# Norming the second graph's rows straight behind the first, with x loaded ahead of the adjacencies, at the start of an attention stage

## The chip, the cores and the metric

One core of one Trainium2 chip runs the whole program. The metric is the device time of one execution in microseconds; a kernel is timed in several runs, and the median counts. The rows below come from one profiled execution, whose times count from its first instruction.

## The reference, cut to what matters

x has the shape (16, 512, 128): 16 graphs of 512 nodes with 128 features; adj is (16, 512, 512), int32. Four layers follow each other, each of the form x = x + layer(layernorm(x)): a graph attention, a mixture of experts, a relational graph convolution, and a second mixture of experts. The change is in the attention alone, of which these lines matter:

```python
m = jnp.mean(x, axis=axis, keepdims=True)
v = jnp.var(x, axis=axis, keepdims=True)
return (x - m) / jnp.sqrt(v + eps)
...
allowed = (adj > 0) | (jnp.swapaxes(adj, 1, 2) > 0) | eye
qkv = x @ Wqkv.T + bqkv
...
scores = jnp.einsum('bhqd,bhkd->bhqk', q * scale, k)
scores = jnp.where(allowed[:, None], scores, -jnp.inf)
attn = jax.nn.softmax(scores, axis=-1)
ctx = jnp.einsum('bhqk,bhkd->bhqd', attn, v)
```

## The kernel before, in words

**Units and iterations.** In `attend` the 16 graphs are cut into 32 units of 4 heads each (graph b has units 2b and 2b + 1). All engines walk through the same iterations, `it` from -5 to 31, each with four steps `kt`. In iteration `it` TensorE makes the final scores of unit `it` (`by_key`, the mask products, `values`), and the first scores of unit `it + 2` (`by_query`), from which VectorE takes the row maxima (`maximum`). So the first score product of the stage is that of unit 0 in iteration -2, and the dense attention (`by_key` of unit 0) begins with iteration 0.

**Preparing a graph.** Graph b is prepared in two iterations: `first_of(it) == b` in the one (graph 0 in iteration -5, graph 1 in iteration -3, graph 2 in iteration -1), `second_of(it) == b` in the next. In the first, the adjacencies are turned on TensorE (`adj_turned`, 8 transposes of 128x128 for each of two halves) and so is the normed x (`x_turned`, 4 transposes). In the second come the projections to q, k and v, which ScalarE and VectorE split into a high and a low part (`high`, `low`); SyncE stores the parts to `qk_d` (`store_parts`, 6 DMAs) and loads them from there by units (`load_unit`, 4 DMAs, into `a_qs` and `a_ks`). Before TensorE reads a unit, all four of its loads must have landed (`unit_in`).

**norm(b).** It is split over two engines. VectorE waits for x in `x_in` and makes the mean and the variance (4 BATCH_NORM_STATS2, 4 BATCH_NORM_AGGREGATE, into `a_mv`). GpSimd takes the inverse root with a Newton step and scales x into `a_xn` (8 instructions, L328 to L341). When `xn_ready` counts it, TensorE may turn it and SyncE may store it.

**adjacencies.** `load_adj(b)` brings 1 MB of int32 into one of two buffers. `clamp(b)` makes bf16 of it: for graphs 0 and 1 on VectorE (L512), from graph 2 on on GpSimd (L297). `mask(b)` adds the turned adjacencies (VectorE for graphs 0 and 1, L518 and L520; GpSimd from graph 2 on, L313 and L315). `look(b)` on VectorE (L507) takes a maximum over them for a later layer.

**GpSimd's other work.** It also splits the expert weights of the later layers into high and low parts, one pack for each b: `load_pack` (a DMA from GpSimd's own queue), `split` (2 instructions, 3 DMAs).

**Queues.** Each engine works through its program in the order in which it is written, and waits on semaphores. VectorE's order ahead of the iterations is: two memsets, norm(0), clamp(0), memsets of `a_va` and `a_kinds`, clamp(1), two memsets. In iteration -5 come mask(0) and look(0), in iteration -4 low(0), in iteration -3 norm(1), mask(1) and look(1). GpSimd's order is norm(0), load_pack(0), a memset of `a_nothing`, and then for each b: norm(b) if b > 0, mask(b) from b = 2 on, clamp(b + 2), load_pack(b + 1), split(b). SyncE's order is that of the first lines of the diff, and then by iterations load_unit, shift, store_ctx, store_rows and store_parts; `store_rows(b)` waits for `xn_ready`, stores `xn`, loads x(b + 3), waits for clamp(b), loads adj(b + 2), waits for the turned adjacencies and stores them.

Of the kernel before, what the change touches and what calls it, by code (L numbers as in the profile page):

```python
# [87 lines left out]
def bcast_rows(ap, n):  # L88

    return ap.partition_broadcast(n)  # L90
# [14 lines left out]
WAYS = 3  # L105


def first_of(it):

    b, late = divmod(it + LEAD, 2)  # L110
    return b if late == 0 and 0 <= b < B else None
# [25 lines left out]
def attend(nc, x, adj, wqkv, bqkv, identf, identb, xn_d, qk_d, adjT_d, ctx_d, many, packs):  # L137
# [3 lines left out]
    with ExitStack() as c:  # L141
# [69 lines left out]
        with nc.Block() as block:  # L211
            @block.sync
            def _(sp):
                def load_adj(b):
                    sp.dma_start(adj_i[:, b % 2], adj[b].rearrange("(t p) m -> p t m", p=P)).then_inc(adj_in[b % 2], 16)

                def load_x(b):
                    sp.dma_start(x_raw[:, b % WAYS], x[b].rearrange("(t p) d -> p t d", p=P)).then_inc(x_in[b % WAYS], 16)

                def store_rows(b):  # L220
                    sp.wait_ge(xn_ready, b + 1)
                    sp.dma_start(xn_d[b].rearrange("(t p) d -> p t d", p=P), xn[:, b % 2]).then_inc(xn_out[b % 2], 16)
                    if b + WAYS < B:
                        load_x(b + WAYS)
                    if b + 2 < B:
                        sp.wait_ge(adj_cast, b + 1)
                        load_adj(b + 2)
                    sp.wait_ge(adjT_sb, 2 * b + 2)
                    sp.dma_start(adjT_d[b], adjT[:, b % 2]).then_inc(adjT_out[b % 2], 16)

                def store_parts(b):
                    for side, order in enumerate(((0, 0, 1), (0, 1, 0))):
                        sp.wait_ge(parts_ready, 2 * b + side + 1)
                        for n, part in enumerate(order):
                            sp.dma_start(qk_d[b, side, n].rearrange("d h n -> (d h) n"), parts[:, b % 2, side, part].bitcast(F32)).then_inc(parts_out[b % 2], 16)

                def load_unit(u):
                    b, g = divmod(u, GROUPS)
                    k = u % AHEAD
                    sp.wait_ge(parts_out[b % 2], 96 * (b // 2 + 1))  # L240
                    if u >= AHEAD:
                        sp.wait_ge(s2_ps, TILES * (u - AHEAD + 1))
                    else:
                        sp.wait_ge(ones, k + 1)
                    for side, into in enumerate((qs[k], ks[k])):
                        src = qk_d[b, side].rearrange("s d h n -> (s d) h n")
                        for half in range(2):
                            sp.dma_start(into[half * HALF:half * HALF + SCORE].bitcast(F32),
                                         src[:, g * GH + half:(g + 1) * GH:2]).then_inc(unit_in[k], 16)

                def shift(u):
                    k = u % AHEAD
                    sp.wait_ge(nmx_ready, u + 1)
                    for half in range(2):
                        mine = slice(half * TILES // 2, (half + 1) * TILES // 2)
                        row = qs[k][half * HALF + SCORE:half * HALF + SCORE + 1]
                        sp.dma_start(row.bitcast(F32).rearrange("o h n -> o (h n)"), nmx[mine, u % 2].bitcast(F32)).then_inc(shift_in[k], 16)

                def store_ctx(u):
                    sp.wait_ge(ctx_sb, u + 1)  # L260
                    sp.dma_start(ctx_d[u], ctx[:, u % 2]).then_inc(ctx_out[u % 2], 16)

                load_adj(0)
                load_x(0)
                sp.dma_start(wT[:], wqkv).then_inc(weights_in, 16)
                sp.dma_start(bqk[:], bqkv[0:2 * D].rearrange("(a p) -> p a", p=P), allow_slow_non_contiguous=True).then_inc(weights_in, 16)
                sp.dma_start(bv[:], bcast_rows(bqkv[2 * D:3 * D], P)).then_inc(weights_in, 16)
                load_adj(1)
                for b in range(1, WAYS):
                    load_x(b)  # L270
                for it in range(FIRST, UNITS):
                    if 0 <= it + 3 < UNITS:
                        load_unit(it + 3)
                    if 0 <= it + 1 < UNITS:
                        shift(it + 1)
                    if it >= 1:
                        store_ctx(it - 1)
                    if first_of(it) is not None:
                        store_rows(first_of(it))
                    if second_of(it) is not None:  # L280
                        store_parts(second_of(it))
                store_ctx(UNITS - 1)
                for k in range(2):
                    sp.wait_ge(ctx_out[k], 16 * (UNITS // 2))
                    sp.wait_ge(xn_out[k], 16 * PAIRS)
                    sp.wait_ge(adjT_out[k], 16 * PAIRS)

            @block.gpsimd
            def _(pool):
# [13 lines left out]
                def load_pack(n):  # L303
                    given, _, hc, wide_ = pack_of(n)
                    nc.gpsimd.dma_start(w_raw[:, n % 2, 0:wide_ + hc + 1], given).then_inc(w_came[n % 2], 16)
# [37 lines left out]
                def split(n):  # L343
# [17 lines left out]
                nc.gpsimd.affine_select(out=eye_less[:], in_=eye_less[:], compare_op=ALU.not_equal, fill=-1.0,  # L361
                                        base=0, pattern=[[-1, P]], channel_multiplier=1).then_inc(pool_consts, 1)
                norm(0)
                load_pack(0)
                nc.gpsimd.memset(nothing[:], 0.0).then_inc(pool_consts, 1)
                pool.wait_ge(pool_consts, 5)
                for b in range(B):
                    if b > 0:
                        norm(b)
                    if b >= 2:  # L370
                        mask(b)
                    if b + 2 < B:
                        clamp(b + 2)
                    if b + 1 < B:
                        pool.wait_ge(w_gone, 48 * b)
                        load_pack(b + 1)
                    split(b)
# [82 lines left out]
            def _(dve):  # L460
# [15 lines left out]
                def norm(b):  # L476
                    h, n = b % 2, 7 * b
                    dve.wait_ge(x_in[b % WAYS], 16 * (b // WAYS + 1))
                    if b >= 2:
                        dve.wait_ge(xn_ready, b - 1)  # L480
                    if b >= 1:
                        dve.wait_ge(var_ready, b)
                    for t in range(NT):
                        nc.vector.bn_stats(stats[:, t], x_raw[:, b % WAYS, t]).then_inc(ln_own, 1)
                    dve.wait_ge(ln_own, n + 4)
                    for t in range(NT):
                        nc.vector.bn_aggr(mv[:, h, t], stats[:, t]).then_inc(*((var_ready, 1) if t == NT - 1 else (ln_own, 1)))  # L487
# [21 lines left out]
                def clamp(b):  # L509

                    dve.wait_ge(adj_in[b % 2], 16)
                    nc.vector.tensor_scalar(adj_b[:, b % 2], adj_i[:, b % 2], 0.0, 5.0, ALU.max, ALU.min).then_inc(adj_cast, 1)  # L512
# [10 lines left out]
                    nc.vector.memset(ks[k][:].bitcast(F32), 1.0).then_inc(ones, 1)  # L523
                norm(0)
                clamp(0)
                nc.vector.memset(va[:], 0.0).then_inc(cleared, 1)
                dve.wait_ge(cleared, 1)
                nc.vector.memset(va[:, :, :, :, HD:HD + 1], 1.0).then_inc(cleared, 1)
# [7 lines left out]
                for it in range(FIRST, UNITS):  # L536
                    for kt in range(NT):
                        u = it + 2
                        if 0 <= u < UNITS:
                            maximum(u, kt * GH)  # L540
                        if kt == 0 and second_of(it - 1) is not None:
                            values_in(second_of(it - 1), s1[bank["work", it - 1, 3]])
                        if kt >= 2 and second_of(it) is not None:
                            low(second_of(it), kt - 2, s1[bank["work", it, kt - 1]])
                        if 0 <= u < UNITS:
                            for hh in range(1, GH):
                                maximum(u, kt * GH + hh)
                        if kt == 0 and first_of(it) is not None and first_of(it) > 0:
                            norm(first_of(it))
                        if kt == 2 and first_of(it) in (0, 1):  # L550
                            mask(first_of(it))
                        if kt == 3 and first_of(it) is not None:
                            look(first_of(it))
# [1707 lines left out]
```

## Time and profile before

| | |
|---|---|
| median of 3 runs | 1665.52 us (1659.76 to 1669.05) |
| the profiled execution | 1662.6 us |
| its span, first to last instruction | 1660.8 us |
| its mean granted TensorE clock | 0.921 of full |
| TensorE matmuls busy | 1394.5 us (84%) |
| VectorE busy | 1169.4 us (70%) |
| ScalarE busy | 1032.0 us (62%) |
| GpSimd busy | 987.7 us (59%) |

In the profile PE is TensorE's matrix part and PEld its weight load, DVE is VectorE, ACT ScalarE, POOL GpSimd, and SPq SyncE's queue, which issues DMAs. A busy share is an average over the whole span, and the stages of this kernel have different limits; so the stage around the change has to be read by itself. Line numbers (L629) are those of the kernel printed above. The tiles of the attention stage have names with a_ in front.

### The profile page before, as it was taken

Reading aid. Unit: us, or ns where it says so; the run is one execution under the profiler, and the core shown is the slowest. Engines: PE = TensorE matmul, PEld = TensorE weight load, DVE = VectorE, ACT = ScalarE, POOL = GpSimd, SP = SyncE. Lnnn points to the kernel's source line nnn. Section 1 sums busy time; section 2 is a strip of 40 time slices with the busy share of each in tenths; the row PEclk is TensorE's granted clock in tenths of the full one; section 3 lists DMA queues with packets and bytes.
Section 4 is the critical chain, followed back from the end, with each engine's and each line's share of the span. In section 5 each row is a group of like instructions: output and inputs, shape, how many; then the busy total and the mean of one; then the engine's idle time right before and its main releaser. Section 6 shows DMA issues by size and latency. Waiting matters only on the chain. (4 is left out here: it accounts for less than half of the span.)

```text
span 1660.8 us, 30270 instructions
## 1 busy us (share of the span) xinstructions
PE 1394.5 (84%) x8621; PEld 849.5 (51%) x8621; DVE 1169.4 (70%) x4062; ACT 1032.0 (62%) x2014; POOL 987.7 (59%) x931
## 2 busy tenths in 40 slices
PE   2899999999999967999967778629998599999940
PEld 1334343434334325777755555416766477777730
DVE  5777777777777715899977777616877577777736
ACT  2267776677677644777736555517766187777734
POOL 5665666866764004277767777732777746666650
PEclk7599999999999987999969999959999699999975
DMA  6756676777865224244137666433442466666619
GB/s 209 216 166 210 185 213 189 217 228 212 222 195 175 52 76 134 92 118 123 45 122 229 202 202 203 144 117 116 150 140 63 178 225 230 234 233 235 233 51 295
DMA packets 180267, 285.65 MB, mean 172 GB/s; under 512 B 23077, under 2 KB 98601, under 8 KB 175145
## 3 DMA queue, kind: packets, MB, share of 16 engines
q1 hardware_dynamic: 154096, 227.23, 45.1%
q0 software_dynamic: 24064, 56.47, 10.2%
q8 instruction: 58, 0.95, 0.3%
q14 instruction: 73, 0.59, 0.1%
q10 hardware_dynamic: 1976, 0.42, 0.1%
HBM read 178.01 MB, written 105.76 MB: 171 GB/s over the span
## 5 line engine op out<-in xcount | busy, mean ns | idle before, releaser
L472 DVE CUSTOM_DVE_ANT_0 a_junk<-a_s,a_nm 128x512 bf16<-128x512 f32 x512 | 333.7, 686 | 144.6 <-PE a_s L576 144.1
L911 POOL DMA_INDIRECT y_d<-e_ys,e_goal x312 | 323.7, 1037 | 157.6 <-issue 80.2
L387 ACT ACTIVATE a_pt<-a_s 128x512 f32<-128x512 f32 x512 | 277.1, 596 | 158.5 <-PE a_s L597 158.0
L973 DVE TENSOR_TENSOR e_h_low<-e_h_full,e_h_high 128x512 fp32r<-128x512 f32 x234 | 162.2, 696 | 63.8 <-ACT e_h_full L1040 63.6
L576 PE MATMUL a_s<-a_ks,a_qs 48*128 48x512 f32 x512 | 192.0, 579 | 9.0 <-DVE a_parts L491 3.1
L1258 POOL DMA_INDIRECT xs_d<-f_xo,f_slot_i x128 | 124.3, 971 | 76.3 <-DVE f_slot_i L1489 41.3
L1794 POOL DMA_INDIRECT xs_d<-g_xo,g_slot_i x128 | 124.8, 975 | 40.1 <-issue 36.4
L607 PE MATMUL a_ps_c<-a_pt,a_va 128*32 128x512 f32 x1024 | 136.5, 604 | 0.0
L597 PE MATMUL a_s<-a_nm,a_eye_less 64*128 64x512 bf16 x512 | 131.5, 391 | 0.9
L586 PE MATMUL a_s<-a_qs,a_ks 49*128 49x512 f32 x512 | 130.6, 506 | 0.0
L586 PEld LDWEIGHTS a_s<-a_qs,a_ks 49*128 49x128 f32 x512 | 48.4, 185 | 138.4 <-ACT a_pt L387 115.6
L297 POOL TENSOR_SCALAR a_adj_b<-a_adj_i 128x2048 bf16<-128x2048 int32 x14 | 99.2, 7084 | 27.0 <-DMA a_adj_i<-adj 26.5
L591 PE MATMUL a_s<-a_nm,a_eye_less 64*128 64x512 bf16 x512 | 101.5, 392 | 0.0
L576 PEld LDWEIGHTS a_s<-a_ks,a_qs 48*128 48x128 f32 x512 | 71.3, 200 | 48.0 <-DVE a_mx L472 37.6
L313 POOL TENSOR_TENSOR a_nm<-a_adj_b,a_adjT 128x2048 bf16<-128x2048 bf16 x14 | 57.1, 4081 | 44.5 <-issue 39.5
L1039 ACT ACTIVATE e_h_high<-g_xw,p_pack 128x512 fp32r<-128x512 f32 x78 | 53.8, 689 | 32.3 <-PE g_xw L1078 32.3
L1580 PE MATMUL f_up<-f_yT,f_w1T 128*128 128x512 f32 x128 | 66.8, 620 | 8.0 <-ACT f_yT L1313 6.9
L1593 PE MATMUL f_down<-f_w2T_c,f_hT 128*128 128x128 f32 x512 | 67.6, 275 | 0.0
L597 PEld LDWEIGHTS a_s<-a_nm,a_eye_less 64*128 64x128 bf16 x512 | 35.3, 94 | 58.4 <-PE a_s L591 44.0
L1593 PEld LDWEIGHTS f_down<-f_w2T_c,f_hT 128*128 128x128 f32 x512 | 62.3, 192 | 0.0
L328 POOL TENSOR_SCALAR a_spread<-a_mv 128x4 f32<-128x4 f32 x16 | 4.6, 285 | 90.7 <-DVE a_mv L487 90.5
L1101 PE MATMUL f_small<-identf,e_yT 128*128 128x128 f32 x156 | 24.7, 282 | 37.9 <-DVE e_ys L989 37.9
(362 smaller groups left out, 3636.6 us busy)
## 6 DMA issues: line engine op xcount, KB each, us to landing
p_pack<-split_d SPq DMA_DIRECT2D x39, 1026.5 KB, 5.5
qk_d<-a_parts SPq DMA_DIRECT2D x96, 256.0 KB, 3.4
e_xs<-xs_d SPq DMA_DIRECT2D x78, 260.0 KB, 4.7
p_pack<-split_d SPq DMA_DIRECT2D x39, 513.5 KB, 3.8
a_adj_i<-adj SPq DMA_DIRECT2D x16, 1024.0 KB, 8.3
a_qs<-qk_d SPq DMA_DIRECT2D x64, 192.0 KB, 4.1
a_ks<-qk_d SPq DMA_DIRECT2D x64, 192.0 KB, 5.1
adjT_d<-a_adjT SPq DMA_DIRECT2D x16, 512.0 KB
```

The costliest lines, as they stand in the source:

```text
L387: nc.scalar.activation(pt[:, m], s2[hh][:], ACT.Exp).then_inc(exp_done, 1)
L472: nc.vector.tensor_tensor_reduce(out=junk[:, n % 4], in0=s1[bank["scores", u, j]][:], in1=mask_of(u // GROUPS)[:, qt], scale=1.0, scalar=- ...
L576: nc.tensor.matmul(take(at)[:], strip(qs[k], hh, SCORE, slice(qt * P, (qt + 1) * P)), strip(ks[k], hh, SCORE, slice(0, N)), start=True, st ...
L586: nc.tensor.matmul(s2[hh][:], strip(ks[k], hh, SCORE + 1, slice(kt * P, (kt + 1) * P)), strip(qs[k], hh, SCORE + 1, slice(0, N)), start=Tr ...
L591: nc.tensor.matmul(s2[hh][:], eye_less[mine], mask_of(u // GROUPS)[mine, kt], start=False, stop=False).then_inc(half_masked, 1)
L597: nc.tensor.matmul(s2[hh][:], eye_less[other], mask_of(u // GROUPS)[other, kt], start=False, stop=True).then_inc(s2_ps, 1)
L607: mm = nc.tensor.matmul(ps_c[32 * hh:32 * hh + 32, :], va[:, b % WAYS, kt, g * GH + hh], pt[:, kt * GH + hh], start=(kt == 0), stop=(kt == ...
L911: g.indirect_dma_start(self.y_d, bass.IndirectOffsetOnAxis(self.goal[:, h, t:t + 1], 0), self.ys[:, h, t], None).then_inc(self.y_out[h], 16)
L973: v.tensor_tensor(self.h_low[:, h, f], self.h_full[:, h, f], self.h_high[:, h, f].bitcast(F32), ALU.subtract).then_inc(self.low_sb, 1)
L1258: nc.gpsimd.indirect_dma_start(xs_d, bass.IndirectOffsetOnAxis(slot_i[:, b % XO, k, t:t + 1], 0), xo[:, b % XO, t], None).then_inc(sent[b ...
L1593: mm = nc.tensor.matmul(ps, hT[:, b % 2, f, at], w2T_c[:, f], start=False, stop=(f == FC - 1))
L1794: nc.gpsimd.indirect_dma_start(xs_d, bass.IndirectOffsetOnAxis(slot_i[:, b % XO, k, t:t + 1], 0), xo[:, b % XO, t], None).then_inc(sent[b ...
```

## The change

On SyncE, x of graph 0 is loaded ahead of adjacency 0, and x of graph 1 behind it, ahead of the weights. On GpSimd and on VectorE norm(1) moves from its place by iterations to the prologue: on GpSimd straight behind norm(0), on VectorE behind norm(0) and clamp(0). Nothing else is changed, and no instruction is added or removed.

```diff
--- before.py
+++ after.py
@@ -260,13 +260,14 @@
                     sp.wait_ge(ctx_sb, u + 1)
                     sp.dma_start(ctx_d[u], ctx[:, u % 2]).then_inc(ctx_out[u % 2], 16)
 
+                load_x(0)
                 load_adj(0)
-                load_x(0)
+                load_x(1)
                 sp.dma_start(wT[:], wqkv).then_inc(weights_in, 16)
                 sp.dma_start(bqk[:], bqkv[0:2 * D].rearrange("(a p) -> p a", p=P), allow_slow_non_contiguous=True).then_inc(weights_in, 16)
                 sp.dma_start(bv[:], bcast_rows(bqkv[2 * D:3 * D], P)).then_inc(weights_in, 16)
                 load_adj(1)
-                for b in range(1, WAYS):
+                for b in range(2, WAYS):
                     load_x(b)
                 for it in range(FIRST, UNITS):
                     if 0 <= it + 3 < UNITS:
@@ -361,11 +362,12 @@
                 nc.gpsimd.affine_select(out=eye_less[:], in_=eye_less[:], compare_op=ALU.not_equal, fill=-1.0,
                                         base=0, pattern=[[-1, P]], channel_multiplier=1).then_inc(pool_consts, 1)
                 norm(0)
+                norm(1)
                 load_pack(0)
                 nc.gpsimd.memset(nothing[:], 0.0).then_inc(pool_consts, 1)
                 pool.wait_ge(pool_consts, 5)
                 for b in range(B):
-                    if b > 0:
+                    if b > 1:
                         norm(b)
                     if b >= 2:
                         mask(b)
@@ -523,6 +525,7 @@
                     nc.vector.memset(ks[k][:].bitcast(F32), 1.0).then_inc(ones, 1)
                 norm(0)
                 clamp(0)
+                norm(1)
                 nc.vector.memset(va[:], 0.0).then_inc(cleared, 1)
                 dve.wait_ge(cleared, 1)
                 nc.vector.memset(va[:, :, :, :, HD:HD + 1], 1.0).then_inc(cleared, 1)
@@ -545,7 +548,7 @@
                         if 0 <= u < UNITS:
                             for hh in range(1, GH):
                                 maximum(u, kt * GH + hh)
-                        if kt == 0 and first_of(it) is not None and first_of(it) > 0:
+                        if kt == 0 and first_of(it) is not None and first_of(it) > 1:
                             norm(first_of(it))
                         if kt == 2 and first_of(it) in (0, 1):
                             mask(first_of(it))
```

## Rows read from the trace of the kernel before

**Rows 1.** The page's head: the span and its instructions.

```profile
span 1660.8 us, 30270 instructions
```

**Rows 2.** Busy us by stretch: PE, PEld, DVE, ACT, POOL; clock, DMA share, GB/s.

```profile
20.00:43.00 23.00, 4.73 (x30) 3.51 (x28) 11.33 (x18) 5.05 (x5) 16.00 (x15) 0.59 0.66 209
43.00:60.00 17.00, 13.71 (x29) 5.92 (x28) 11.62 (x34) 3.85 (x4) 5.76 (x1) 0.50 0.85 255
...
80.00:100.00 20.00, 19.89 (x114) 7.97 (x118) 13.86 (x43) 13.34 (x24) 11.10 (x7) 0.86 0.60 166
120.00:200.00 80.00, 79.76 (x537) 31.84 (x535) 60.35 (x176) 56.89 (x98) 50.71 (x41) 1.00 0.64 195
```

**Rows 3.** TensorE in order of time: start us, us, instructions, idle time before.

```profile
11.46 1.87 PE L621 MATMUL a_s<-identb,a_adj_b 128*128 128x128 bf16 x16 [11.46 <-ACT a_bias L429]
15.85 1.12 PE L629 MATMUL a_s<-identf,a_xn 128*128 128x128 f32 x4 [2.52 <-POOL a_xn L341]
...
24.23 1.87 PE L621 MATMUL a_s<-identb,a_adj_b 128*128 128x128 bf16 x16 [2.26 <-DVE a_parts L491]
42.09 1.12 PE L629 MATMUL a_s<-identf,a_xn 128*128 128x128 f32 x4 [16.00 <-POOL a_xn L341]
43.14 1.53 PE L576 MATMUL a_s<-a_ks,a_qs 48*128 48x512 f32 x3
...
75.13 0.80 PE L586 MATMUL a_s<-a_qs,a_ks 49*128 49x512 f32 x2
```

**Rows 4.** GpSimd in order of time, 10 to 62 us.

```profile
10.28 1.11 POOL L328 TENSOR_SCALAR a_spread<-a_mv 128x4 f32<-128x4 f32 x1 [7.17 <-DVE a_mv L487]
...
16.55 0.96 POOL L365 MEMSET a_nothing<- 128x1024 f32 x1
25.01 7.10 POOL L297 TENSOR_SCALAR a_adj_b<-a_adj_i 128x2048 bf16<-128x2048 int32 x1 [7.50 <-DMA a_adj_i<-adj]
...
37.42 0.22 POOL L328 TENSOR_SCALAR a_spread<-a_mv 128x4 f32<-128x4 f32 x1
...
41.00 1.04 POOL L341 TENSOR_TENSOR a_xn<-a_xn,a_r 128x512 f32<-128x512 f32 x1
54.24 7.08 POOL L297 TENSOR_SCALAR a_adj_b<-a_adj_i 128x2048 bf16<-128x2048 int32 x1 [12.21 <-DMA a_adj_i<-adj]
```

**Rows 5.** The tile a_ks, 28 to 34 us: unit 0's last loads and their landing.

```profile
L248 SPq DMA_DIRECT2D a_ks<-qk_d x2: 427/428/430, 30.8 to 31.3; - x2
...
DMA to landing us min/median/max: 4.3/4.6/5.0
```

**Rows 6.** VectorE in order of time, 8 to 31 us.

```profile
8.90 0.87 DVE L484 BATCH_NORM_STATS2 a_stats<-a_x_raw 128x6 f32<-128x128 f32 x4 [4.24 <-DMA a_x_raw<-x]
...
10.11 1.19 DVE L512 TENSOR_SCALAR a_adj_b<-a_adj_i 128x2048 bf16<-128x2048 int32 x1
...
15.88 2.72 DVE L512 TENSOR_SCALAR a_adj_b<-a_adj_i 128x2048 bf16<-128x2048 int32 x1
...
20.67 1.15 DVE L518 TENSOR_TENSOR a_nm<-a_adj_b,a_adjT 128x2048 bf16<-128x2048 bf16 x1
...
23.34 1.40 DVE L491 SCALAR_TENSOR_TENSOR a_parts<-a_s,a_bias,a_parts 128x512 fp32r<-128x512 f32 x2
...
27.30 3.31 DVE L518 TENSOR_TENSOR a_nm<-a_adj_b,a_adjT 128x2048 bf16<-128x2048 bf16 x1 [0.78 <-ACT a_adjT L406]
```

**Rows 7.** DMA issues: count, KB each, median us to landing; 28 to 31 and 0 to 60 us.

```profile
a_qs<-qk_d SPq DMA_DIRECT2D x2, 192.0 KB, 3.4
...
a_w_raw<-pack POOLq DMA_DIRECT2D x2, 257.5 KB, 4.5
```

**Rows 8.** The line of look, whole span: ns least, median, most; first and last start.

```profile
L507 DVE TENSOR_TENSOR a_kinds<-a_kinds,a_adj_b x16: 1215/2060/3021, 22.2 to 519.0; 128x2048 bf16<-128x2048 bf16 x16
```

**Rows 9.** SyncE's queue in order of time.

```profile
16.78 0.55 SPq L215 DMA_DIRECT2D a_adj_i<-adj  x1
...
42.06 0.38 SPq L222 DMA_DIRECT2D xn_d<-a_xn  x1
```

## The prediction

> **What bounds the kernel now.** I began with the page's head, for the profile's own time [rows 1], then cut the span into stretches [rows 2], because the change acts in the first 45 us and what it is worth depends on who sets the pace afterwards. From 120 us on TensorE is busy 79.76 of 80 us at the full clock: from there attention runs at TensorE's pace, so a microsecond by which its dense work starts earlier is a microsecond off the end, and no other engine can take it back. From 20 to 43 us it is the other way round: TensorE is busy 4.73 of 23 us.
>
> The order-of-time view of TensorE says what that hole is [rows 3]. Its 16 adjacency transposes of graph 1 start at 24.23 and take 1.87 us. The transposes of graph 1's normed x start at 42.09, after 16.00 us of idleness ended by GpSimd's `a_xn`. The first score product follows at 43.14, the dense attention at 75.13. GpSimd's rows show why `xn` is late [rows 4]: it clamps graph 2's adjacencies from 25.01 to 32.11, splits one weight pack, and only then runs norm(1), whose first instruction starts at 37.42 and last ends at 42.04: 8 instructions, 4.6 us. It had nothing to do before 25.01: the wait on the adjacencies was 7.50 us. So norm(1) fits into a hole.
>
> The question is what else the first score product needs. It needs unit 0 of q and k in SBUF. Its last two loads are issued at 30.8 and 31.3 and land 4.3 to 5.0 us later [rows 5], so between 35.6 and 36.3; I take 36.0. That is the wait which takes over from norm(1), and the whole cover is 43.14 - 36.0 = 7.1 us, not 16.
>
> **The change, part by part.**
>
> *norm(1) on GpSimd, behind norm(0).* The same 4.6 us, in the hole between 15.8 and 25.0. Its results come near 18 instead of 42.04. TensorE can turn x of graph 1 at once behind the adjacencies of graph 1 (24.23 + 1.9 + 1.1, so by 27.3), long ahead of 36.0. Cost: nothing, the cover being the idle 7.50 us. If that cover were gone, clamp(2) would slip, and graph 2's turn on TensorE comes only behind unit 0's scores, which start at 43.14 now.
>
> *norm(1) on VectorE, behind clamp(0).* 4 statistics and 4 aggregates, so 1.25 us by norm(0)'s own (8.90 to 10.11 at clamp(0)'s start, which overlaps their end) [rows 6], ahead of everything that leads to q and k of graph 0: three memsets, clamp(1), two memsets, mask(0), look(0), low(0). That is the path that sets 36.0: low(0) runs from 23.34 to 24.74 [rows 6], and the stores of its parts and then the loads of unit 0 stand behind it. But the loads are reordered too. x(0) lands at 8.90 today, behind adj(0), although norm(0) is first in order; adj(0) is there when clamp(0) wants it at 10.11. With x(0) in front it should land near 6.0: it is issued near 2.4, where adj(0) is now, and a load of 192 KB on quiet engines takes 3.4 us to land [rows 7], one of 256 KB a little more. norm(0) ends near 7.3. adj(0) comes when x(0) comes now, the same bytes being ahead, 8.9: clamp(0) 8.9 to 10.1, norm(1) to 11.35. Today clamp(0) ends at 11.30. The added 1.25 us is paid by the 1.2 us that clamp(0) moves up: sum 0. If x(1) is not there at 10.1, it is dearer by at most the 1 us its 256 KB take at 255 GB/s [rows 2].
>
> *The weights behind x(1).* Another 256 KB in front: 0.7 to 1.0 us. TensorE starts near 12.3 instead of 11.46. Its next work waited for `a_xn` till 15.85 [rows 3], and norm(0) on GpSimd, 5.5 us long, now ends near 12.8; so x of graph 0 is turned near 14.3, 1.5 us earlier, and q and k are ready before VectorE comes to low(0). Cost nothing, gain nothing: VectorE's own queue sets 23.34.
>
> *VectorE beside GpSimd.* Now the part that decides. Some VectorE instructions stand still while GpSimd works. clamp(0) takes 1.19 us, clamp(1) 2.72: it starts at 15.88 and ends 1.09 us after GpSimd's memset of `a_nothing` (16.55 + 0.96) [rows 4, 6]. mask(0) takes 1.15 with GpSimd idle, mask(1) 3.31 inside GpSimd's clamp of 7.10. look takes 1215 ns at least and 3021 ns at most [rows 8]. So such an instruction pays up to 1.5 to 2.2 us. Two terms follow.
> a) clamp(1) now meets norm(1) on GpSimd, whose instructions are at most 1.05 us long. It should wait for one of them, not for a DMA issue and a memset in a row: 0.5 to 1.5 us less than the 1.53 lost now. Bounds -1.5 and +1.1 (if it waits for all that still stands behind it). I take -0.7.
> b) clamp(2) starts earlier. SP issues adj(2) when norm(0) is done: at 16.78 now [rows 9], near 13.8 then; by today's 8.2 us it lands at 22.0, and it can't land before 18 (4.1 us for 1 MB at 255 GB/s). Mask(0) and look(0) will stand between 20.0 and 22.7. Today they ran with GpSimd idle. I expect clamp(2) to start near 21, inside them, and one of the two to pay what mask(1) pays, 3.31 - 1.15 = +2.2. Bounds: 0 if adj(2) lands after look(0), +6.4 if the instruction stands still for the whole 7.1 us.
> The Trainium skill (GPSIMD Engine Reference, Key points) says that GpSimd shares its SBUF interfaces with VectorE, and that the contention is with VectorE instructions in a two-port mode or with two inputs from SBUF. By it clamp, mask and look can pay, statistics and memsets cannot; it speaks against moving GpSimd's work forward, and without it the sum would be 2.2 us better.
>
> *DMA.* c) GpSimd is some 4 us earlier with clamp(2), so the next pack load (257.5 KB) and the first pack stores fall beside the loads of unit 0, where today only part of the load did [rows 7]. Bounds 0 and +1.2 (257.5 KB at 209 GB/s); I take +0.5. The Trainium skill (DMA: Bandwidth & Descriptors, Queues, rings and completion order) says that an engine alternates between its queues packet by packet; by that c would be nearer 1.0 and the gain half a microsecond less. SP is never held by norm(1) now: the four DMAs of store_rows(1) (xn, x(4), adj(3), adjT(1)), issued from 42.06 [rows 9], and the four loads of unit 1 go out straight behind unit 0's, 10 us earlier. They are queued behind unit 0; unit 1 then goes out ten microseconds earlier and its reader comes five earlier, and adj(3), for which clamp(3) waited till 54.24 [rows 4], only gets better.
>
> **Sum.** The first score product starts at 36.0 - 0.7 + 2.2 + 0.5 = 38.0 instead of 43.14: 5.1 us earlier. From there to 75.13 the same 32.0 us (VectorE and TensorE alternate), then TensorE's pace. The profiled execution took 1662.6 us (span 1660.8 and 1.8 around it), 2.9 below the median of the runs, 1665.5. 1662.6 - 5.1 = 1657.5 for such an execution, 1665.5 - 5.1 = **1660.4** for the median, 0.3% less. What a measurement can tell from no change is about 0.5%, 8.3 us: it is less than that.
>
> **The rivals.**
> A. *look(0) gets by.* adj(2) lands after 21.5. b = 0, and the product starts at 35.8: 7.3 us gained, up to 8.6 with a at -1.5 and c at 0. 1656.9 to 1658.2. For it: 8.2 us of landing gives 22.0. Against: less lies ahead of adj(2) than today.
> B. *The whole clamp blocks.* b = +6.4: 0.9 us gained, 1664.6. Against: mask(1) ended at 30.61, 1.5 us before GpSimd's clamp.
> C. *The clock doesn't come along.* The granted clock is 0.50 from 43 to 60, still 1.2 GHz, and 0.86 on the mean of 80 to 100 [rows 2], so full from some 5.6 us into it, 10.4 us behind 75.13. I let it move along. If it rose at the same moment as now, the 5.1 us would run at half speed: 2.6 us gained, 1663.
> D. *Slower: the moved DMAs fall in among unit 0.* If the engines served what SP has issued side by side, unit 0 would land with the batch: 0.79 + 0.26 + 0.26 + 1.05 + 0.52 + 0.79 = 3.67 MB at 255 GB/s, 14.4 us from 31.0: 45.4, and 2.3 us slower, 1667.8; with b on top 1670. It decides from the point where unit 0 lands after 43.14. Against: adj(3), whose issue follows 42.06 at once, was there at 54.24 although the 0.79 MB of unit 1 had been queued right behind adjT(1) by then, and unit 0's last load took under 5.0 us with a pack load beside it [rows 5]: what is issued first is served first. The Trainium skill (same page and section) says that an engine takes its descriptors in ring order; by that D is out.
> E. *It does nothing:* the product waits for something else near 43. No row names one.
>
> **Chances and range.** My forecast (gain 3 to 6.8) 0.48; A 0.28; B and C together 0.14; D 0.07; E 0.03. A lies at the border of 0.5%, and the runs themselves spread over 9 us: half of A and a fifth of the forecast count as faster, D's upper end and a little of the rest as slower. Faster 0.24, within 0.69, slower 0.07. The range takes in A's 8.6 and B, and 3 us of the spread on each side: 1653 to 1667. The forecast's own is 1658 to 1663.
>
> **What would show it.** GpSimd's 8 instructions of norm(1) between 12.8 and 19, TensorE's turn of x(1) at 26 to 27, and the idle time ahead of the first score product ended by the loads of q and k (SP's queue) instead of `a_xn`. mask(0) or look(0) over 2 us, overlapped by a GpSimd clamp that starts near 21. Dense attention near 70. Wrong if the first product doesn't start between 35 and 41, if low(0) ends before 23.5 (A) or after 28 (B), or if a later stage moves by itself.

## The result, and the profile after

The changed kernel takes 1656.2 us (median of 20 runs, 1651.6 to 1660.2) against 1663.4 us for the kernel before (20 runs): a ratio of 0.9953, 95% interval 0.9941 to 0.9964. By the medians that is 7.1 us less, where 5.1 were forecast. The profiled execution took 1656.0 us, with a span of 1654.2.

TensorE in order of time, after (compare [rows 3]; the line numbers are 3 higher):

```profile
12.50 1.86 PE L624 MATMUL a_s<-identb,a_adj_b 128*128 128x128 bf16 x16 [12.50 <-ACT a_bias L431]
14.15 1.06 PE L632 MATMUL a_s<-identf,a_xn 128*128 128x128 f32 x4
...
25.37 1.06 PE L632 MATMUL a_s<-identf,a_xn 128*128 128x128 f32 x4
36.27 1.22 PE L579 MATMUL a_s<-a_ks,a_qs 48*128 48x512 f32 x3 [9.84 <-DMA a_ks<-qk_d]
...
68.25 0.80 PE L589 MATMUL a_s<-a_qs,a_ks 49*128 49x512 f32 x2
```

x of graph 1 is turned at 25.37 instead of 42.09, and then TensorE waits 9.84 us more, now for the load of k. The first score product starts at 36.27 instead of 43.14, the dense attention at 68.25 instead of 75.13, both 6.9 us earlier.

GpSimd, after (compare [rows 4]):

```profile
12.40 0.23 POOL L329 TENSOR_SCALAR a_spread<-a_mv 128x4 f32<-128x4 f32 x1 [0.17 <-POOL a_xn L342]
...
15.96 1.04 POOL L342 TENSOR_TENSOR a_xn<-a_xn,a_r 128x512 f32<-128x512 f32 x1
16.94 1.26 POOL L306 DMA_DIRECT2D a_w_raw<-pack  x1
18.21 0.96 POOL L367 MEMSET a_nothing<- 128x1024 f32 x1
23.11 7.09 POOL L298 TENSOR_SCALAR a_adj_b<-a_adj_i 128x2048 bf16<-128x2048 int32 x1 [3.93 <-DVE a_kinds L509]
```

norm(1) is where it was expected. But clamp(2) starts at 23.11, released by VectorE's look(0) (the maximum into `a_kinds`), and not by the load of adj(2).

VectorE, after (compare [rows 6]):

```profile
8.77 1.44 DVE L514 TENSOR_SCALAR a_adj_b<-a_adj_i 128x2048 bf16<-128x2048 int32 x1 [2.13 <-DMA a_adj_i<-adj]
...
15.99 2.09 DVE L514 TENSOR_SCALAR a_adj_b<-a_adj_i 128x2048 bf16<-128x2048 int32 x1
20.15 1.16 DVE L520 TENSOR_TENSOR a_nm<-a_adj_b,a_adjT 128x2048 bf16<-128x2048 bf16 x1
21.68 1.22 DVE L509 TENSOR_TENSOR a_kinds<-a_kinds,a_adj_b 128x2048 bf16<-128x2048 bf16 x1
22.82 1.40 DVE L493 SCALAR_TENSOR_TENSOR a_parts<-a_s,a_bias,a_parts 128x512 fp32r<-128x512 f32 x2
26.79 1.92 DVE L520 TENSOR_TENSOR a_nm<-a_adj_b,a_adjT 128x2048 bf16<-128x2048 bf16 x1 [1.97 <-ACT a_adjT L408]
```

mask(0) and look(0) take 1.16 and 1.22 us, undisturbed; low(0) starts 0.5 us earlier. Unit 0's k, after (compare [rows 5]):

```profile
L248 SPq DMA_DIRECT2D a_ks<-qk_d x2: 427/432/436, 29.9 to 30.4; - x2
...
DMA to landing us min/median/max: 5.2/5.5/5.9
```

It is issued 0.9 us earlier and lands 0.9 us slower.

### The profile page after: what moved, and what is told of

It reads as the page before. It is cut to its first block and busy times, and to the rows that moved or that the text cites. A ratio compares the mean times of both kernels' runs of the same rounds, so it can differ in the third digit from the quotient of the medians.

```text
span 1654.2 us, 30270 instructions
## 1 busy us (share of the span) xinstructions
PE 1395.0 (84%) x8621; PEld 852.3 (52%) x8621; DVE 1167.8 (71%) x4062; ACT 1031.7 (62%) x2014; POOL 989.9 (60%) x931
```

## The experiments

All edits are against the changed kernel unless said otherwise. "Product" is the start of the first score product, "dense" that of the first product of `by_key`, "last copy" the last context copy, with which attention ends. The number behind "Measured" is the ratio of the run's time to that of the kernel before, with its 95% interval; the changed kernel has 0.9953 (0.9941 to 0.9964). The intervals of most variants overlap with it, so what a variant does is read from the front of its trace, and its total is given beside that.

**The norms without the load order.**

```diff
-                load_x(0)
                 load_adj(0)
-                load_x(1)
+                load_x(0)
...
-                for b in range(2, WAYS):
+                for b in range(1, WAYS):
```

> The changed kernel with the loads in the old order (adj(0), x(0), weights, adj(1), x(1), x(2)). Theory 1 (the first score product waits for unit 0 of q and k, and VectorE's queue up to low(0) sets when these land): VectorE's norm(1) now waits in the prologue for an x(1) that is loaded behind adj(1), some 3 us, so low(0) ends near 27 instead of 24.2 and the first score product starts near 38.5 instead of 36.3; about 4.5 us faster than the kernel before. Theory 2 (the gain comes from x lying in front of the adjacencies): no gain. If x(1) is there in time: 36.5, and the load order is worth nothing.

Measured: 0.9984 (0.9972 to 0.9996). Product 39.93, dense 71.91.

```profile
10.05 1.19 DVE L513 TENSOR_SCALAR a_adj_b<-a_adj_i 128x2048 bf16<-128x2048 int32 x1
14.71 0.87 DVE L485 BATCH_NORM_STATS2 a_stats<-a_x_raw 128x6 f32<-128x128 f32 x4 [3.46 <-DMA a_x_raw<-x]
...
26.54 1.40 DVE L492 SCALAR_TENSOR_TENSOR a_parts<-a_s,a_bias,a_parts 128x512 fp32r<-128x512 f32 x2
```

VectorE stands 3.46 us for x(1) in front of everything that leads to low(0), which is 3.7 us later than in the changed kernel; the product is 3.7 later too, and 1.4 later than I had expected. (clamp(0) also starts 1.3 us later, and clamp(1), which finds GpSimd idle, is 0.9 us shorter.) The order of the loads is worth half of the gain, because without it the moved statistics are a new wait on the path.

**The load order without the norms** (the kernel before, with only SyncE's part of the change).

> The kernel before with the new load order alone, norm(1) in its old places. Theory 1: GpSimd's clamp(2) starts near 22 instead of 25, so norm(1) ends near 39 and TensorE still waits for a_xn; first score product near 40, 3 us faster. Theory 2 (the load order is the gain): near 36, 7 us faster.

Measured: 0.9983 (0.9970 to 0.9996). Product 39.41, dense 71.38.

```profile
21.28 7.10 POOL L298 TENSOR_SCALAR a_adj_b<-a_adj_i 128x2048 bf16<-128x2048 int32 x1 [7.23 <-DMA a_adj_i<-adj]
...
33.69 0.22 POOL L329 TENSOR_SCALAR a_spread<-a_mv 128x4 f32<-128x4 f32 x1
```

norm(1) is still behind clamp(2) and the split, and xn of graph 1 comes at 38.3; it would not be enough alone. Low(0) ends at 22.26 here, and unit 0's last load, issued near 28.4, lands within 6.0 us, so unit 0 is there 5 us before the product. Both halves together gain more than either, 6.9 against 3.2 and 3.7. That the two make 6.9 in sum is a coincidence: one run is held by the load of k, the other by `a_xn`.

**VectorE's part of norm(1) back in its place behind low(0)**, GpSimd's part still in front of clamp(2).

```diff
                 clamp(0)
-                norm(1)
...
-                        if kt == 0 and first_of(it) is not None and first_of(it) > 1:
+                        if kt == 0 and first_of(it) is not None and first_of(it) > 0:
```

> The changed kernel with VectorE's part of norm(1) back in its old place (behind low(0)), GpSimd's part still in front of clamp(2). Theory 1: GpSimd waits for the statistics until 25 and runs norm(1) from 25 to 30, clamp(2) from 31 to 38, which nobody needs yet; VectorE's queue is 1.2 us shorter ahead of low(0), no pack load lies beside unit 0, and the first score product starts between 34.8 and 36.0, not later than in the changed kernel. Rival: clamp(2) that late holds something up (adj(3), graph 2), and the first dense score is later than 68.3 although the first product is early.

Measured: 0.9955 (0.9938 to 0.9972).

```profile
14.84 1.23 DVE L514 TENSOR_SCALAR a_adj_b<-a_adj_i 128x2048 bf16<-128x2048 int32 x1
...
20.80 1.40 DVE L493 SCALAR_TENSOR_TENSOR a_parts<-a_s,a_bias,a_parts 128x512 fp32r<-128x512 f32 x2
```

```profile
29.79 1.12 PE L631 MATMUL a_s<-identf,a_xn 128*128 128x128 f32 x4 [6.83 <-POOL a_xn L342]
33.32 1.22 PE L578 MATMUL a_s<-a_ks,a_qs 48*128 48x512 f32 x3 [2.41 <-DMA a_ks<-qk_d]
```

The product is at 33.32, earlier than I had bounded it: the queue is 1.2 us shorter, and clamp(1) finds GpSimd idle and takes 1.23 us instead of 2.09. low(0) starts at 20.80 instead of 22.82: that is what VectorE's norm(1) costs in the prologue, 1.2 us by itself and 0.9 because GpSimd's half, which waits for it, then runs beside clamp(1). The last microsecond is the way from the issue of unit 0's first load to the product, 6.3 us instead of 7.2. I put it down to the pack loads: the first is issued at 29.68 here, 2.6 us behind unit 0's first load, and the next at 38.7, where the changed kernel issues one at 30.26, 1.2 us behind. This run doesn't show that by itself; two of the runs below do. xn of graph 1 at 29.8 is early enough. Dense 65.30: clamp(2), now at 31.56, holds nothing up. Run again on one chip with the changed kernel:

> The changed kernel with VectorE's part of norm(1) in its old place, once more, on the same chip as the changed kernel. Its first score product is 3 us earlier (33.3 against 36.3), so if all of it reaches the end, it is 3 us faster than the changed kernel, some 10 us faster than before; if the later stages give it back, both are equal at 7 us.

Measured: 1654.2 us and 0.9938 (0.9918 to 0.9957) against the kernel before, where the changed kernel had 1658.9. Product 33.21, dense 65.18. At the front of the trace it is 3 us ahead of the changed kernel both times. In the totals it is 4.7 us ahead in these medians, with intervals that just overlap (six runs here, twelve of the changed kernel), and not ahead in the first timing, where the ratios are 0.9955 and 0.9953. So it is likely the better kernel, and its total does not yet show it beyond doubt.

**look(0) behind low(0).** (`look(0)` leaves iteration -5 and is called in iteration -4 behind the second `low`.)

> The changed kernel with look(0) on VectorE moved behind low(0). Theory 1 (VectorE's queue up to low(0) sets when unit 0 lands): low(0) ends 1.2 us earlier, near 23.0, and the first score product starts near 35.1 instead of 36.3. GpSimd's clamp(2) waits for look(0), so it starts near 24.3 instead of 23.1. Rival: the product is bound by something else and stays at 36.3. Dense attention 32.0 us behind the product.

Measured: 0.9953 (0.9933 to 0.9972). Low(0) ends at 23.18, 1.0 us earlier; the product is at 34.04, 2.2 earlier; dense 66.02. One microsecond is VectorE's queue. The other I had not counted: clamp(2) starts at 24.52, so the next pack's load is issued at 31.68, 3.7 us behind unit 0's first load instead of 1.2, and from that issue to the product it is 6.0 us instead of 7.2.

**The pack work behind clamp(3).**

```diff
+                    if b == 0:
+                        continue
+                    if b == 1:
+                        load_pack(1)
+                        split(0)
                     if b + 1 < B:
                         pool.wait_ge(w_gone, 48 * b)
                         load_pack(b + 1)
                     split(b)
```

> The changed kernel with the load of pack 1 and the split of pack 0 moved behind clamp(3) on GpSimd. If the pack load beside unit 0's loads is what makes them land 5.2 to 5.9 us after issue instead of 4.3 to 5.0, they land in 4.3 to 5.0 again and the first score product starts near 35.4 instead of 36.3. Rival: they land late because xn, x(4), adj(3) and adjT(1) are queued right behind them; then the landing stays at 5.2 to 5.9 and the product at 36.3.

Measured: 0.9960 (0.9942 to 0.9977). Product 35.01, with low(0) where it was (22.88). Unit 0's k:

```profile
DMA to landing us min/median/max: 4.1/4.3/4.5
```

So the pack work beside unit 0 costs 1.3 us, and the DMAs queued right behind on SyncE's own queue, which are still there, cost nothing that shows. The edit moves the load and the three stores of the split together; which of them it is, the last two variants below tell. But dense is at 70.14, 35.1 us behind the product instead of 32.0:

```profile
58.17 0.54 POOL L306 DMA_DIRECT2D a_w_raw<-pack  x1 [5.02 <-DMA split_d<-a_w_raw]
...
63.35 0.23 POOL L329 TENSOR_SCALAR a_spread<-a_mv 128x4 f32<-128x4 f32 x1
```

Two packs now stand back to back, the second waits 5.02 us for the stores of the first, and norm(2) behind them starts at 63.35 instead of 59.17; TensorE waits 3.08 us for it. The gain at the product is lost on another queue.

**Memsets behind low(0) as well.** (The memsets of `a_va`, `a_kinds` and the last two `a_ks` stand between `low` and `look(0)`. In the second of the two kernels VectorE's `norm(1)` moves too, to just ahead of these memsets.)

> The same, with the memsets of a_va, a_kinds and the last two a_ks also moved behind low(0). low(0) can't end before its high parts are made (19.9 + 0.7), so near 21.5 instead of 24.2; the first score product near 33.5, 2.8 us earlier than in the changed kernel, 9.6 earlier than before. Rival: xn of graph 1 or the adjacencies of graph 1 on TensorE then come last. Dense attention 32.0 us behind the product unless norm(2) on GpSimd is late.

> The version the runs point to: low(0) first as above, and VectorE's norm(1) straight behind low(0), ahead of the memsets and look(0). GpSimd's norm(1) runs from 22 to 27, clamp(2) from 28, the next pack load falls behind unit 0's loads, which then land in 4.3 to 5.0 us. First score product near 31.5 to 32.5, 11 us earlier than before. Rival: VectorE's norm(1) out of the prologue gains nothing, since low(0) waits for its high parts: 33.5 as in the run before it.

Measured: 0.9961 (0.9944 to 0.9979) and 0.9963 (0.9948 to 0.9978). Products at 32.38 and 34.44, dense at 67.71 and 68.53, against 68.25 in the changed kernel: next to nothing left of the gain. In the first of the two:

```profile
29.57 7.10 POOL L298 TENSOR_SCALAR a_adj_b<-a_adj_i 128x2048 bf16<-128x2048 int32 x1 [8.82 <-DVE a_kinds L509]
...
29.88 5.29 DVE L520 TENSOR_TENSOR a_nm<-a_adj_b,a_adjT 128x2048 bf16<-128x2048 bf16 x1
```

```profile
32.38 1.22 PE L585 MATMUL a_s<-a_ks,a_qs 48*128 48x512 f32 x3 [1.18 <-DMA a_ks<-qk_d]
37.43 3.24 PE L585 MATMUL a_s<-a_ks,a_qs 48*128 48x512 f32 x5 [3.84 <-DVE a_mx L474]
```

With look(0) so late, clamp(2) starts just before mask(1); mask(1) takes 5.29 us beside it, and the row maxima that TensorE's fourth product needs stand behind mask(1). Neither theory had that. The second was to have its product at 31.5 to 32.5, and missed:

```profile
26.95 0.80 POOL L306 DMA_DIRECT2D a_w_raw<-pack  x1
```

```profile
34.44 1.22 PE L585 MATMUL a_s<-a_ks,a_qs 48*128 48x512 f32 x3 [2.42 <-DMA a_ks<-qk_d]
```

In the first of the two the loads of unit 0 are issued from 26.45, k lands within 4.6 us, and no pack load is issued between 18.97 and 36.73. In the second they are issued from 26.62, the first pack's load goes out at 26.95 between them, k takes 5.3 and 6.5 us, and the product is 7.8 us behind the first issue instead of 5.9. No pack store is issued before 40 in either. So a pack load beside unit 0 is enough to make it late, without the stores.

**The same kernels again**, for what varies by itself.

> The kernel before once more, for its trace. If the moment at which TensorE's clock comes back is fixed by the kernel, it is again some 10 us behind the start of the dense attention (75.1, full at 85.4) and the last context copy near 607. If it is chance, it lies anywhere from 3 to 11 us behind, and the last copy up to 3.5 us earlier. The time from the last context copy to the end, 1053.6 us in the first trace, tells how much the later stages vary by themselves.

> A third trace of the kernel before: first score product 42.5 to 43.2, dense attention 74.5 to 75.2, clock full 10 to 11 us behind it if that belongs to the kernel; last context copy near 607.

> The changed kernel once more. The front of it is fixed by waits and should repeat: first score product 36.0 to 36.5, dense attention 68.0 to 68.5. If the clock's return, 2.8 us behind the dense start in the first trace against 10.3 and 10.7 in the two traces of the kernel before, belongs to the kernel, it repeats within 1 us; if it is chance, it lies anywhere from 3 to 11 us behind, and the last context copy anywhere from 597.5 to 601.

> A third trace of the changed kernel: the front again 36.3 and 68.3; the clock's return as in the run of the changed kernel before this one, if it belongs to the kernel.

The changed kernel's second timing gave 1658.9 us and 0.9965 (0.9952 to 0.9979), the kernel before 1664.0. The traces:

| trace | product | dense | mean clock in the 20 us from there | last copy | dense to last copy | last copy to end |
|---|---|---|---|---|---|---|
| before | 43.14 | 75.13 | 0.74 | 607.2 | 532.1 | 1053.6 |
| before, again | 42.53 | 74.52 | 0.74 | 606.7 | 532.2 | 1052.2 |
| before, third | 43.03 | 75.00 | 0.94 | 604.4 | 529.4 | 1056.2 |
| changed | 36.27 | 68.25 | 0.93 | 597.8 | 529.5 | 1056.4 |
| changed, again | 36.57 | 68.54 | 0.72 | 600.5 | 532.0 | 1056.4 |
| changed, third | 36.62 | 68.59 | 0.70 | 600.9 | 532.3 | 1058.8 |

(The windows start at 75 and 68.) Two of the rows with the clock, from the view by stretch (columns as in [rows 2]), the changed kernel's first and third trace:

```profile
68.00:88.00 20.00, 19.56 (x117) 8.08 (x116) 16.52 (x41) 13.46 (x23) 16.04 (x9) 0.93 0.74 226
```

```profile
68.00:88.00 20.00, 19.80 (x95) 7.83 (x94) 14.66 (x36) 10.36 (x20) 16.40 (x9) 0.70 0.63 205
```

A mean of 0.93 is 2.8 us at half speed, one of 0.70 is 12 us. TensorE is as busy in both. Product and dense repeat within 0.6 us. The clock doesn't: TensorE's return from 1.2 to 2.4 GHz lies 2 to 11 us behind the dense start, in either kernel, and the late ones cost attention 2.7 us. Of the 9.4 us by which attention ended earlier in the first pair of traces, 2.6 were this chance.

## Why the prediction was right

The total was in the range of 1653 to 1667, and 0.3% less was forecast where 0.47% (0.36 to 0.59) was measured. But my own forecast, a gain of 3 to 6.8 us and 1658 to 1663, is just missed by the 7.1 us and the 1656.2; the number is that of rival A (7.3 us, chance 0.28), and the range held because it took A in. The mechanism held: TensorE's wait passed from `a_xn` to the loads of unit 0, so 7 us were to be had and not 16; the dense attention followed 32.0 us behind the product as before, and attention at TensorE's pace gave nothing of it back: with an early return of the clock it takes 529.4 us before and 529.5 after, with a late one 532.2 and 532.2. From three traces each, dense starts at 74.9 and 68.5 on the mean: 6.4 us. The two timings say 7.1 and 5.1. Behind attention the three traces of the changed kernel are 3.2 us longer on the mean (1057.2 against 1054.0), each kernel's own spread being 2.4 and 4.0. The traces of the variants show the same: from the last copy to the end it is 1056.1 to 1061.7 us in the nine traces whose attention ends by 600.9, and 1052.2 to 1056.2 in the five that end it later. That speaks against chance; the timings, 7.1 and 5.1 us against 6.4 at the front, leave little room for a loss of 3 to 4 us. It stays open whether the later stages give part of the gain back. By terms, to the first product:

| term | forecast | measured | from |
|---|---|---|---|
| clamp(1), a | -0.7 | -0.5 | clamp(1) takes 2.09 instead of 2.72, the prologue ahead of it 0.1 more; low(0) at 22.82 instead of 23.34 |
| a wait for GpSimd, b | +2.2 | 0 | mask(0) 1.16, look(0) 1.22 |
| low(0)'s end to the loads' issue | 0 | -0.4 | 5.2 before, 4.8 after |
| pack load beside unit 0, c | +0.5 | +1.2 | loads' issue to product 7.2, before 6.0 to 36.0 |
| product | 38.0 | 36.3 | |

Term a came as forecast: clamp(1) ends 1.08 us behind an instruction of norm(1) (15.96 + 1.04), and didn't wait for the DMA issue and the memset behind it. The errors partly cancel: b and the earlier issue make 2.6 us too pessimistic, a and c 0.9 too optimistic.

**The step that failed is b**, "I expect clamp(2) to start near 21, inside them, and one of the two to pay what mask(1) pays". It could not: clamp(2) overwrites the buffer that look(0) reads, and GpSimd waits for it in `pool.wait_ge(seen, b - 1)`. The release named in the row of clamp(2) after, VectorE's `a_kinds`, says so, and wherever that is the release, clamp(2) starts 0.2 us behind look(0)'s end. I had priced a collision that the program's own order rules out; rival A was the better case, for a reason it did not give. A's own condition, that adj(2) lands after 21.5, was not met: in the third trace of the changed kernel it is issued at 13.31 and lands 6.9 us later, at 20.2, before look(0) starts. Had the program allowed it, clamp(2) would probably have started beside mask(0) or look(0), which no run tried. The trace of before couldn't show the wait, since the load came later than look(0); the code did.

**c was mis-sized**: 1.2 to 1.3 us, the upper bound, by the run with the pack work moved, and the last pair of variants puts it on the load. The rule of the Trainium skill cited there (DMA: Bandwidth & Descriptors, Queues, rings and completion order), that an engine alternates between its queues, had made it an estimated 1.0, and the runs agree better with it than with my 0.5. D is out: unit 0 landed first with 2 MB queued behind it on the same queue.

**norm(1) on VectorE was not free.** The sum of 0 for it was right against the kernel before (its memset of `a_va` starts at 12.00, before at 11.89), but the earlier clamp(0) was a gain of its own, which the moved statistics spent, together with the 0.9 us by which clamp(1) still waits for GpSimd: without them low(0) is 2.0 us earlier. The clock neither came along with the dense start, as the sum assumed, nor kept its moment, as C had it: it varies by itself.

## What to carry to other kernels

When a wait is taken away, look for what ends second: here it ended 7 us before the first, so 7 us was all that there was to gain. Before pricing a collision between two engines, read every semaphore that the moved instruction waits for, also those that never bind in today's trace. And move only what was late: GpSimd's half of the norm was, VectorE's half was not, and in front of the critical queue it cost 2 us.

## What the runs showed of the hardware

**How long GpSimd holds VectorE.** mask(1) met GpSimd's 7.1 us clamp at several distances: in six of the kernels it started 2.3, 3.7, 0.3, 0.3, 3.1 and 1.3 us behind it and took 3.31, 1.92, 5.29, 5.29, 2.46 and 4.31 us. Its end is always 5.6 us behind the clamp's start (25.01 to 30.61, 23.11 to 28.71, 29.57 to 35.17, 30.40 to 36.00, 21.28 to 26.88, 24.52 to 30.13). Undisturbed it takes 1.15 us, so it stood still until some 4.45 us into the clamp and then ran at its full speed while the clamp still showed 2.6 us of work. For this pair of instructions a clash costs what is left of those 4.45 us, and nothing behind them: look(1), which in the changed kernel starts 6.0 us into the same clamp, takes its usual 1.22 us.

**The clock's return is chance.** The Trainium skill (TensorE: Matmul & The Clock Gate, Part 1) says that how much runs at the low clock varies from run to run of one kernel. The traces here agree: the return lay 2 to 11 us behind the dense start. It was worth 2.7 us of attention, more than the difference between several of the kernels: two traces alone would have told a wrong story.
